# Shared experts moved out of the first block into one of their own beside the first quarter of the scan

### Which function is being tuned?

```python
xn = layernorm(x)                                   # x: (8, 2048, 1024)
x = x + attn(xn) + ffn(xn)

def attn(x):
    xn = rmsnorm(x); v = silu(xn @ v_w.T + v_b)
    dt, Bm, Cm = split(xn @ xproj_w.T)              # 64, 16, 16
    dt = softplus(dt @ dt_w.T + dt_b); A = -exp(A_log)          # A: (1024, 16)
    # the scan, for each of 1024 channels and 16 states, over 2048 tokens:
    #   h = exp(dt*A) * h + (dt*u) * B ;  y = sum over states of h*C
    mx = silu(y + u * D_p)
    ...                                             # projections, causal attention, output gate

def ffn(x):                                         # x: (16384, 1024), all batch elements
    gu = x @ shared_gate_up_w                       # 1024 -> 2 * 2048
    shared = (silu(gu[:, :2048]) * gu[:, 2048:]) @ shared_down_w * sigmoid(x @ shared_gate_w)
    w, idx = top_k(softmax(x @ gate_w), 8)          # 64 experts
    pos = rank of each (token, expert) in token order; slots with pos >= 512 are dropped
    buf[e, slot] = x[tok]
    out_e = (silu(gate part) * up part of buf @ expert_gate_up_w[e]) @ expert_down_w[e]   # 1024 -> 2*512 -> 1024
    return sum of w * out_e[e, slot] over the 8 + shared
```

### Which lines change?

The steps UP and DN leave the first block and make a block of their own, `MID`, ahead of the expert rounds: 80 steps, four of each five with a scan step beside them, so 64 of the 256 scan steps. Expert rounds keep the other 192 scan steps, three in each four rounds. The router steps are spread over DT and V, and the ranking (FB, F, FW) follows behind them at the end of the first block. The 128 scatters of token numbers go into the new block, five ahead of each load of a weight tile from the fourth on. The transposed tokens `s_xnT` are stored to DRAM and read back by the new block. Shared experts' weights have 3 buffers instead of 4. The scan writes over its input (`s_xB`) instead of `s_hh`. The loads of the first expert's weights and rows, and the token table's transposes, move into the new block's end.

```diff
+    xnT_d = dram_t("xnT_d", (D, L), BF16)
...
-    for hf in range(2):
-        main += [("UP", (hf, f, s)) for f in range(16) for s in range(2)]
-        main += [("DN", 8 * hf + k) for k in range(8)]
-    side = [("R", g) for g in range(2, 16)] + [("FB", 0)] + [("F", k) for k in range(NO)] + [("FW", 0)]
-    due = [3 * (g + 1) for g in range(14)] + [44] + [46 + k for k in range(NO)] + [64]
+    side = [("R", g) for g in range(2, 16)]
+    due = [(g * 10) // 7 for g in range(14)]
     for i, m in enumerate(main):
         while side and due[0] <= i:
             SEQ.append(side.pop(0))
             due.pop(0)
         SEQ.append(m)
     assert not side
+    SEQ += [("FB", 0)] + [("F", k) for k in range(NO)] + [("FW", 0)]
...
+    s_L = Region(ar, at_x2c, 4096).f32(4, 1024)
+    s_du = Region(ar, at_xc, 4096).f32(4, 1024)
+
+    def load_uL(s, ph):
+
+        gh, c2 = divmod(ph, 2)
+        cols = slice(c2 * 1024, (c2 + 1) * 1024)
+        for g in range(4):
+            if ph:
+                s.wait_ge(S("scan_xB"), 64 * ph - 3 + g)
+            rows = slice((4 * gh + g) * 128, (4 * gh + g + 1) * 128)
+            s.dma_start(out=s_du[:, g, :], in_=xn2T_d[rows, cols]).then_inc(S(f"u_in{g}"), 16)
+            if ph:
+                s.wait_ge(S("scan_dA"), 64 * ph - 3 + g)
+                s.wait_ge(S("scan_du"), 8 * (ph - 1) + 2 * (g + 1))
+            s.dma_start(out=s_L[:, g, :], in_=L_d[rows, cols]).then_inc(S(f"L_in{g}"), 16)
...
+            s.wait_ge(S("L_out"), 16 * 4)
+            load_uL(s, 0)
...
-                elif what == "F":
-                    g.wait_ge(S("gx"), i + 1)
-                    if i == 0:
-                        g.wait_ge(S("none_out"), 16)
-                    for j in range(8):
-                        g.indirect_dma_start(gtab_d, IndirectOffsetOnAxis(s_gx[:, 8 * i + j:8 * i + j + 1], 0),
-                                             s_tok[:, i:i + 1], None, bounds_check=last,
-                                             oob_is_err=False).then_inc(S("gtab_out"), 16)
-            g.wait_ge(S("gtab_out"), 128 * NO)
+                    g.dma_start(out=s_vw, in_=din["v_wT"].rearrange("(c p) d -> p c d", p=128)).then_inc(S("w_in"), 16)
...
+    def times_B(v, u):
+        ph, c2, nn, g, col = scan_step(u)
+        st = u // 4
+        if nn == 0:
+            m = 4 * ph + g
+            v.wait_ge(S(f"u_in{g}"), 16 * (ph + 1))
+            v.wait_ge(S(f"L_in{g}"), 16 * (ph + 1))
+            if ph:
+                v.wait_ge(S("scan_mx"), m - 3)
+            g8 = col // NST
+            v.tensor_scalar(s_ya[:, g, :], s_du[:, g, :], D_p[:, g8:g8 + 1], None, OP.mult).then_inc(S("scan_du"), 1)
+            v.scalar_tensor_tensor(s_du[:, g, :], s_L[:, g, :], -1.0, s_du[:, g, :],
+                                   OP.mult, OP.mult).then_inc(S("scan_du"), 1)
+            v.wait_ge(S("scan_du"), 2 * (m + 1))
+        if g == 0:
+            v.wait_ge(S("sp_act"), 4 * st + 4)
+        if u:
+            v.wait_ge(S("scan_hy"), u)
+            if (u - 1) // 64 % 2 == 0:
+                v.wait_ge(S("scan_cry"), u if u <= 64 else u - 64)
+        v.tensor_tensor(s_xB, s_du[:, g, :], s_bB[st % 2], OP.mult).then_inc(S("scan_xB"), 1)
+
+    def scan(v, u):
+        ph, c2, nn, g, col = scan_step(u)
+        st = u // 4
+        v.wait_ge(S("scan_xB"), u + 1)
+        v.wait_ge(S("scan_dA"), u + 1)
+        if c2:
+            v.wait_ge(S("scan_cry"), 64 * (ph // 2 + 1))
+        init = 0.0 if c2 == 0 else s_cry[:, col:col + 1]
+        v.tensor_tensor_scan(s_xB, s_dA[u % 4], s_xB, init, OP.mult, OP.add).then_inc(S("scan_h"), 1)
+        v.wait_ge(S("scan_h"), u + 1)
+        if u:
+            v.wait_ge(S("scan_ya"), u)
+        v.tensor_tensor(s_hy, s_xB, s_bC[st % 2], OP.mult).then_inc(S("scan_hy"), 1)
+        if c2 == 0:
+            v.tensor_copy(s_cry[:, col:col + 1], s_xB[:, 1023:1024]).then_inc(S("scan_cry"), 1)
+        v.wait_ge(S("scan_hy"), u + 1)
+        v.tensor_tensor(s_ya[:, g, :], s_ya[:, g, :], s_hy, OP.add).then_inc(S("scan_ya"), 1)
+
+    MID = []
+    for hf in range(2):
+        MID += [("UP", (hf, f, sd)) for f in range(16) for sd in range(2)]
+        MID += [("DN", 8 * hf + k) for k in range(8)]
+    mid_at = {m: n for n, m in enumerate(MID)}
+    UPS = [m for m in MID if m[0] == "UP"]
+
+    def mid_unit(n):
+        u = n * 4 // 5
+        return u if (n + 1) * 4 // 5 > u else None
...
+            def load_wgu(u):
+                if u >= 3:
+                    g.wait_ge(S("up_pe"), 2 * (u - 2))
+                g.dma_start(out=s_wgu[u % 3], in_=din["sgu_w"][(u % 16) * 128:(u % 16 + 1) * 128, :].rearrange(
+                    "p (c f) -> p c f", c=8)).then_inc(S(f"wgu_in{u % 3}"), 16)
+
+            for u in range(3):
+                load_wgu(u)
+            g.dma_start(out=s_sdw, in_=din["sdown_w"].rearrange("(c p) d -> p c d", p=128)).then_inc(S("w_in"), 16)
+            last = g.to_reg(E * CAP - 1)
+            for u in range(3, 32):
+                for m in range(5 * (u - 3), min(5 * (u - 2), 8 * NO)):
+                    g.indirect_dma_start(gtab_d, IndirectOffsetOnAxis(s_gx[:, m:m + 1], 0),
+                                         s_tok[:, m // 8:m // 8 + 1], None, bounds_check=last,
+                                         oob_is_err=False).then_inc(S("gtab_out"), 16)
+                load_wgu(u)
+            g.wait_ge(S("up_pe"), 64)
+            g.dma_start(out=s_wg[0], in_=din["egu_w"][0, :, :].rearrange("(hc p) f -> p hc f", p=128)).then_inc(S("wg_in0"), 16)
+            g.memset(s_braw[0], 0.0).then_inc(S("braw_zero"), 1)
+            g.wait_ge(S("braw_zero"), 1)
+            g.wait_ge(S("gt_sb"), 2)
+            lastrow = g.to_reg(L - 1)
+            for sb in range(4):
+                g.indirect_dma_start(s_braw[0][:, sb, :], None, xn_own_d, IndirectOffsetOnAxis(s_gtT[:, sb:sb + 1], 0),
+                                     bounds_check=lastrow, oob_is_err=False).then_inc(S("braw_in0"), 16)
...
+            for n, (what, i) in enumerate(MID):
+                u = mid_unit(n)
+                if u is not None:
+                    spread(t, u + 4)
+                if n >= 2:
+                    t.wait_ge(S("mid_free"), n - 1)
+                if what == "UP":
+                    hf, f, sd = i
+                    w = 16 * hf + f
+                    if sd == 0:
+                        t.wait_ge(S(f"wgu_in{w % 3}"), 16 * (w // 3 + 1))
+                    if f == 0:
+                        t.wait_ge(S(f"xT_in{sd}"), 16 * (hf + 1))
+                    for m in range(2):
+                        for h in range(8):
+                            mm = t.matmul(PAIR[n % 2][m][:, :], s_wgu[w % 3][:, h, m * 128:(m + 1) * 128], s_xT[sd][:, h, :],
+                                          start=(h == 0), stop=(h == 7))
+                    mm.then_inc(S("up_pe"), 1)
+                else:
+                    if i % 8 == 0:
+                        t.wait_ge(S("mid_free"), n)
+                        t.wait_ge(S("w_in"), 16 * 6)
+                    for d in range(2):
+                        for f in range(16):
+                            mm = t.matmul(PAIR[n % 2][d][:, :], s_act[:, f, (i % 8) * 128:(i % 8 + 1) * 128],
+                                          s_sdw[:, f, d * 512:(d + 1) * 512], start=(f == 0), stop=(f == 15))
+                    mm.then_inc(S("dn_pe"), 1)
+                    if i in (11, 13):
+                        half = (i - 11) // 2
+                        t.wait_ge(S("gt_in"), 16 * (half + 1))
+                        if half:
+                            t.wait_ge(S("gt_sb"), half)
+                        t.transpose(pb[0][:, 0:128], s_gtraw.bitcast(F32), c_ident[:, :]).then_inc(S("gt_pe"), 1)
...
+            for n, (what, i) in enumerate(MID):
+                if what == "UP":
+                    k = UPS.index((what, i))
+                    a.wait_ge(S("up_pe"), k + 1)
+                    if k >= 2:
+                        up_done(a, k - 2)
+                    a.activation(s_es1[k % 2], PAIR[n % 2][0][:, :], AF.Silu).then_inc(S("up_act"), 1)
+                else:
+                    a.wait_ge(S(f"xb_in{i % 2}"), 16 * (i // 2 + 1))
+                    a.activation(s_xb[i % 2], s_xb[i % 2], AF.Identity, bias=s_nmr[:, i:i + 1],
+                                 scale=s_rs1[:, i:i + 1]).then_inc(S("xb_act"), 1)
+                u = mid_unit(n)
+                if u is not None:
+                    spread_out(a, u + 4)
+                due = min((n + 4) * 4 // 5, 64)
+                if due - begun >= 2 or (due == 64 and due > begun):
+                    while begun < due:
+                        decay(a, begun)
+                        begun += 1
...
+            def mid_out(n):
+                what, i = MID[n]
+                if what == "UP":
+                    hf, f, sd = i
+                    k = UPS.index((what, i))
+                    if k == 32:
+                        v.wait_ge(S("dn_pe"), 8)
```

(218 more changed lines are left out.)

146 lines of the change are left out of this document (20 added, 126 removed).

### What did one profiled run look like?

One profiled execution on the slowest core, in us unless ns is written; L12 is line 12 of the kernel. 1 busy time (PEld: TensorE's weight loads), 2 busy tenths in 40 slices (PEclk: granted clock), 3 DMA queues, 4 the chain that ended last, 5 costly groups with the idle time before them and its releaser, 6 DMA issues. The chain is left out here.

```text
span 3419.3 us, 36474 instructions; the slowest of 8 cores (3123.2 to 3419.3 us)
## 1 busy us (share of the span) xinstructions
PE 2151.3 (63%) x13581; PEld 1246.9 (36%) x13791; DVE 2174.2 (64%) x2821; ACT 1763.9 (52%) x2280; POOL 780.7 (23%) x792
## 2 busy tenths in 40 slices
PE   2156688238936666656666566666566666189998
PEld 2122244013414444434444344444344444034443
DVE  3442134011139999879998798888798888344453
ACT  3253111002137777757777677777677776133331
POOL 0001115532032222212222122221222220222232
PEclk9577799569968777768777787778777777599999
DMA  7778995985278899989999988788988885745553
GB/s 180 194 159 186 170 171 39 58 48 71 87 160 161 175 176 180 190 169 172 179 178 170 209 165 160 150 161 162 198 163 164 157 164 124 258 129 170 162 175 130
DMA packets 260259, 536.12 MB, mean 157 GB/s; under 512 B 35818, under 2 KB 48874, under 8 KB 259554
## 3 DMA queue, kind: packets, MB, share of 16 engines
q0 software_dynamic: 154496, 334.48, 57.8%
q1 hardware_dynamic: 52466, 101.75, 12.9%
q10 hardware_dynamic: 53120, 97.54, 8.1%
HBM read 720.79 MB, written 122.09 MB: 247 GB/s over the span
## 5 line engine op out<-in xcount | busy, mean ns | idle before, releaser
L1057 PE MATMUL sco<-ar 128*128 128x0 bf16 (+1 forms) x4094 | 672.7, 334 | 151.3 <-ACT ar L934 111.5
L1057 PEld LDWEIGHTS sco<-ar 128*128 128x128 bf16 x4096 | 473.9, 117 | 306.5 <-ACT ar L934 117.1
L945 PE MATMUL pb<-ar,s_sel 96*128 96x512 bf16 x256 | 117.1, 457 | 524.6 <-ACT ar L953 524.6
L1072 PE MATMUL pb<-ar 128*128 128x512 bf16 x1983 | 370.3, 324 | 41.2 <-DVE ar L983 26.4
L1102 ACT CAST ar<-pb 128x512 bf16<-128x512 f32 x512 | 286.8, 600 | 206.1 <-PE pb L1072 205.6
L1138 DVE TENSOR_TENSOR ar<-ar 128x1024 f32<-128x1024 f32 x256 | 312.5, 1221 | 87.7 <-ACT ar L953 87.0
L1012 POOL DMA_DIRECT2D ar<-edown_w x64 | 50.5, 789 | 1347.1 <-PE pb L1072 1347.1
L914 POOL DMA_INDIRECT ar<-xn_own_d,ar x256 | 318.6, 1244 | 119.2 <-issue 77.4
L934 ACT COPY ar<-pb 128x1024 bf16<-128x1024 bf16 x256 | 259.2, 1012 | 157.1 <-ACT ar L1102 102.2
L1155 DVE TENSOR_TENSOR ar<-ar 128x1024 f32<-128x1024 f32 x256 | 313.6, 1225 | 13.7 <-DVE ar L1148 0.5
L1148 DVE TENSOR_TENSOR ar<-ar 128x1024 f32<-128x1024 f32 x256 | 313.7, 1225 | 8.8
(11 more groups left out here) (220 smaller groups left out, 3082.8 us busy)
## 6 DMA issues: line engine op xcount, KB each, us to landing
ar<-egu_w POOLq DMA_DIRECT2D x64, 2048.0 KB, 19.6
ar<-edown_w POOLq DMA_DIRECT2D x64, 1024.0 KB, 10.2
out_all<-ar ACTq DMA_DIRECT2D x256, 256.0 KB, 6.1
ar<-xr POOLq DMA_DIRECT2D x64, 512.0 KB, 14.0
ar<-x_own SPq DMA_DIRECT2D x32, 512.0 KB, 12.4
ar<-sgu_w POOLq DMA_DIRECT2D x32, 512.0 KB, 14.0
ar<-tw_bf ACTq DMA_DIRECT2D x36, 256.0 KB, 3.1
tw_bf<-tail_w POOLq DMA_DIRECT2D x33, 256.0 KB, 11.3
```

The source lines that it names most:

```text
L1057: mm = t.matmul(out, s_wg[ex % 2][:, h, m * 512 + ic * 128:m * 512 + (ic + 1) * 128], rows, start=(h == 0), stop=(h == 7))
L1072: mm = t.matmul(out, s_eact[e % 2][:, i, ic * 128:(ic + 1) * 128], cols, start=(i == 0), stop=(i == 3))
```

### How long did it take before?

| | busy us (core 0) | share of the span |
|---|---|---|
| span of core 0, the slowest | 3419.3 | |
| spans of the 8 cores | 3123.2 to 3419.3 | |
| TensorE matmul | 2151.3 | 63% |
| TensorE weight load | 1246.9 | 36% |
| VectorE | 2174.2 | 64% |
| ScalarE | 1763.9 | 52% |
| GpSimd | 780.7 | 23% |
| software DMA queue | 334.48 MB | 57.8% of 16 engines' span |

### What was expected?

Loads and ranking bound the first block, VectorE's coupled work the new block, weight transfers with TensorE and ScalarE the rounds: 1100 (560 plus 540) + 1665 + 505 = 3270 us; predicted 3275 us, range 3190 to 3370.

### Did it help?

Run time went down by 3.8%.

The changed kernel takes 3282.96 us (median of 4 runs, 3282.0 to 3286.32), the kernel before beside it 3417.99 us: a ratio of 0.9622, interval 0.9587 to 0.9657. Faster by 3.8%. The profiled execution took 3282.4 us.

A forecast was written before the change was run, and what follows sets the result against it.

The forecast's parts named there:

- The rounds: Expert rounds: stop at about 6.5 us each instead of 7.5, held by weight transfers and by TensorE and ScalarE together.
- VectorE's new 5.2 us: Expert rounds: VectorE's work a round with scan steps in three of four, 0.75 x 6.1 + 0.7 = 5.2 us.
- the 1665 forecast: All expert rounds: 256 x 6.5 = 1665 us, some 245 us less than before.
- The ScalarE half: Expert rounds: the part of the 6.5 us limit put on TensorE and ScalarE together, beside weight transfers.
- The first block: Start of kernel without shared experts and scatter stall: bound by loads, then the ranking; ends at about 560 us.
- The term of 75 us: End of the first block: the ranking of tokens behind the last router tile takes 75 us more.
- the 480 us forecast: First block: last router tile at about 510 us, less the weights that now come later, some 480 us.
- The new block: Shared experts with 64 scan steps, ahead of the rounds: 540 us, coupled and with 20 us to fill, ending at 1100.
- VectorE's 460 us of work: New block: 64 scan steps of 6.1 us, 64 products of 0.7 us and 16 pairs of sums, about 460 us.
- TensorE's part at 370 us: New block: 16 matmuls for each of 64 units up and 32 for each of 16 down, some 370 us.
- the stall of the kernel before: First block: the stretch where TensorE waits behind token scatters, busy only 19 of 85 us, is lost with the change.
- The tail: Behind the expert rounds: about 505 us, which the change leaves alone.

### Why the prediction of 3275 us came out right, and where its steps did not

**The main cause.** The kernel became faster because 64 of the 256 scan steps left the expert rounds, which VectorE paced, for a block in which VectorE had been almost idle. With all scan steps put back into the rounds and everything else of the change kept, the ratio to the kernel before was 1.0026 (0.9953 to 1.01): nothing was left of the 3.8%. On one chip the 64 steps cost about 200 us in the rounds (1921 us with 256 steps in them, 1721 with 192, in the changed kernel with its scatters in one burst) and 58 us beside the shared experts (562 us against 504). On a third chip the changed kernel's ratio was 0.974 (0.9633 to 0.9846), so the direction holds and the size of the gain differs from chip to chip.

**The rounds.** The prediction said that they would stop at 6.5 us, above VectorE's new 5.2 us, held by weight transfers and by TensorE and ScalarE together. They took 6.62 us each on core 0 and 6.64 on core 1, 1694 and 1700 us against the 1665 forecast. The mechanism was right, in both halves. The number was a judgment: the slice that it was read from gave 7.0 us of DMA time a round (share 0.94), which taken as it stands would have left the round at 7.0, while over all rounds the share was 0.87, 6.5 us. VectorE's 5.2 us carry a small slip of the sum: a scan step's operations add up to 5.9 to 6.0 us and not 6.1, and 0.75 x 6.1 + 0.7 is 5.3; VectorE was busy 5.1 us a round (1306/256). In the changed kernel TensorE waited 342 us of 1600 for gate and up weights, where it had waited 37 us before:

```profile
PE sco L1160 <- DMA ar<-egu_w: 342.2, 37, 29.5
```

With half of an expert's gate and up weights left out (1 MB written), the changed kernel's round fell from 6.72 to 6.31 us on one chip and no further, since TensorE then waited 299 us for ScalarE's copies of the transposed rows. The same cut in the kernel before gave a ratio of 0.992 (0.9868 to 0.9973), about 0.1 us a round. So the transfers became the limit through the change. What sets their pace is open: 8 cores draw on the memory at the same time, and no run separated memory from DMA engines. Nor did one try another order of issue. GpSimd waited 1069 us of 1600 for TensorE to free a buffer, and after each such wait it issued the down weights and four gathers of rows before the next expert's gate and up weights:

```profile
2233.04 0.78 POOL L1121 DMA_DIRECT2D ar<-edown_w  x1 [36.37 <-PE pb L1175]
2234.12 1.87 POOL L1058 DMA_INDIRECT ar<-xn_own_d,ar  x1 [0.31 <-issue]
...
2241.36 0.96 POOL L1050 DMA_DIRECT2D ar<-egu_w  x1
```

That is 8.3 us in this place and 6 to 8 us in its neighbours, ahead of a transfer that lands 24.2 us after its issue, in a kernel that takes 26.5 us for an expert. So late issue may set the pace as well as slow transfer; the half load shortens only the second. An estimate from the shapes of the arrays: an expert's weights are 6.3 MB in f32, and 1 MB of results is written, which makes 7.3 MB in 26.5 us, 275 GB/s for each core, with the gathered rows and the tail's weights on top. The Trainium skill's page "DMA: Bandwidth & Descriptors", section "Bandwidth", gives each of two cores that stream from one memory about 358 GB/s; by that the rounds stood, as an estimate, at three quarters of the memory's limit or more, which no run here tests.

**The ScalarE half** is a matter of order. ScalarE's busy share is only 72% (1222 of 1695 us), but the copy that frees TensorE for the next expert stands in its queue behind two exponentials and the two table loads around them, 1.28 + 2.19 + 1.28 us in the timeline of the kernel with half the weights:

```profile
2203.36 0.69 PE L1070 MATMUL pb<-s_identity_bf,ar 128*128 128x128 bf16 x8
2210.54 3.64 PE L1161 MATMUL sco<-ar 128*128 128x0 bf16 x16 [6.49 <-ACT ar L1079]
```

```profile
2202.23 1.28 ACT L816 ACT_TABLE_LOAD   x1
2203.52 2.19 ACT L816 ACTIVATE ar<-ar,s_expA 128x1024 f32<-128x1024 f32 x2
2205.73 1.28 ACT L1194 ACT_TABLE_LOAD   x1
2207.02 0.60 ACT L1194 ACTIVATE ar<-sco 128x512 f32<-128x512 f32 x1
2207.51 0.58 ACT L808 COPY ar<-pb 128x512 f32<-128x512 f32 x1
2207.98 1.09 ACT L1207 CAST ar<-pb 128x512 bf16<-128x512 f32 x2
2209.11 0.33 ACTq L1209 DMA_DIRECT2D out_all<-ar  x1
2209.47 1.01 ACT L1079 COPY ar<-pb 128x1024 bf16<-128x1024 bf16 x1 [0.40 <-ACT ar L1207]
```

The last transposes had been done by TensorE at 2204.05 us (8 matmuls from 2203.36 on), the copy began at 2209.47, and TensorE's next expert at 2210.54 us, after 6.5 us without work. The Trainium skill's page "ScalarE activation tables: per-element evaluation and per-set limits", section "What a function is on this engine", puts two functions of different sets one table load of 1283 ns apart; the trace agrees. That the order is what costs 5 us an expert is read from this timeline, and a kernel with another order wasn't tried.

**The first block** was forecast to end at 560 us; on core 0 the next block's first matmul began at 498 us (514 on core 1). The term of 75 us for the ranking of tokens behind the last router tile was too large, and the prediction gave no rows for it; in the kernel before, the ranking is interleaved with shared-expert steps. By itself, its 128 slot steps ran in 30 us, from 453 to 483 us. They also began 27 us earlier than the 480 us forecast for the end of the router, and 15 us passed between their end and the next block's first matmul.

**The new block** was forecast at 540 us, by VectorE's 460 us of work plus coupling and filling; it measured 1033 - 498 = 534 us on core 0. The size was right and the reason was half of it. VectorE's 439 busy us are there, and TensorE, busy 389 us, waited longest for ScalarE's copies for the scan steps (75.8 us) and little for `sgu_w` weight tiles (22.3 us, 498 to 1033 us):

```profile
498.00:1032.00 534.00, 388.62 (x1634) 162.51 (x1635) 439.03 (x423) 225.37 (x262) 203.02 (x165) 0.91 0.73 89
```

```profile
PE pb L800 <- ACT ar L808: 75.8, 40, 18.3
PE sco L955 <- DMA ar<-sgu_w: 22.3, 5, 7.6
```

But with no scan step in it at all the block still took 504 us on another chip, at 75 us of VectorE: TensorE was busy 368 us and waited 90 us for `sgu_w` tiles, which share GpSimd's queue with the scatters. The forecast had no such floor; it put TensorE's part at 370 us. The 64 scan steps, 364 us of VectorE, added only 58 us because they ran for the most part inside time that the block needs without them.

**The scatters.** The prediction booked the stall of the kernel before to the scatters and took it away whole with the first block. That step was too simple. Spread further in the kernel before and with nothing else changed, they gave 1.1% (ratio 0.9888, 0.9812 to 0.9964), which doesn't count as faster at 2%, and the gap in part moved to a later stretch. Put into one burst in the changed kernel, they took back most of the gain (0.9927, 0.9874 to 0.9979; one wait of 149 us). So in the new block the spacing is a condition for the gain, 81 to 114 us, and by itself it brings little.

**The tail** was taken as 505 us; behind the last gating product stood 526 us on core 0 after (516 before). The misses of the sum, -62 for the first block, -6 for the new one, +29 for the rounds and +21 behind them, leave core 0 at 3253 us; core 1, the slowest, has them as -46, -13, +35 and +34 (514, 527, 1700 and 539 us) and comes to 3281 us. The forecast was close in part by luck, because errors of 20 to 60 us had opposite signs.

### What carries over to other kernels?

When one engine paces a long loop and another stretch leaves that engine idle, moving work between them pays the difference of its prices in the two places. Take for the receiving stretch both what it costs without the moved work, here 504 us, and the engine's sum of busy time with it, here 439 us: the second lay below the first, and 364 us of VectorE's work added 58 us. Then look at what stands second and third in the loop: here VectorE's 7.4 us fell to the transfers' 6.6 us, with a hand-over at 6.3 us right beneath, so 378 us less of VectorE work gave 212 us. Small indirect transfers in one queue with weights cost their issue time, here 1.33 us each, so spread them between weight loads and not all ahead of a load that TensorE waits for.

### What was not expected of the hardware?

- A scatter of 128 four-byte numbers took GpSimd 1.33 us to issue (90 in 120 us), while the DMA engines were 3% busy. In the new block with spaced scatters, 43 GB/s were moved at a DMA share of 0.97: the share tells how long packets are under way and not how much is moved.
- The same 2 MB transfer landed 19.5 us after its issue when an expert took 29.8 us, and 24.2 us when it took 26.5 us.
- Three chips ran the kernel before in 3418, 3474 and 3463 us (medians), up to 1.6% apart, and the changed one at ratios of 0.962 and 0.974 on two of them.
